# Expert and attention kernel: five result places, row adds spread over the steps, one normalisation moved to ScalarE

## What was changed

Results have five places instead of three; the two new ones lie in the memory that stages the rows of wide blocks, so ScalarE waits there for the two last results. Which pieces of the first round are loaded early is set by a table: in the first layer three of the first product and none of the second (the others get an index without the mark for "already there", and are sent once, with no wait), in the second layer all of them. In the attention GpSimd adds three blocks ahead of its steps and the others one a step, and the zero fills and the scaling of the gain come behind the first adds. The top two of the gate move from the end of VectorE's step to its begin. The normalisation for the second layer, (x - mean) * r on VectorE, becomes x * r + shift on ScalarE, with shift = -mean * r from VectorE. Hunks that only rename counters or share semaphores between stages are left out.

```diff
--- before.py
+++ after.py
@@ -39,6 +39,8 @@
 BEYOND = 65536.0
 LEAST = 96
 EARLY = 4096
+EARLY13 = (3, 4)
+EARLY2 = (0, 2)
 LN_EXP = "natural_log_exp_and_others"
 SILU = "silu_and_others"
 GELU = "gelu_and_others"
@@ -64,20 +66,35 @@
     return (P2 * r + k) % RING2
 
 
-def loads_before(place, per, nth, r, k):
+def transfers(early, nth, r, k):
+
+    return 2 + (r == 0 and k < early[nth])
+
+
+def loads_before(place, early, per, nth, r, k):
 
     at = place(nth, r, k)
-    return sum(3 if rr == 0 else 2 for n in range(nth + 1) for rr in range(r if n == nth else NR)
-               for kk in range(per) if place(n, rr, kk) == at)
+    return sum(transfers(early, n, rr, kk) for n in range(nth + 1)
+               for rr in range(r if n == nth else NR) for kk in range(per) if place(n, rr, kk) == at)
 
 
 def loaded13(nth, r, ab, k):
 
-    return 16 * (loads_before(place13, P13, nth, r, k) + ab + (2 if r == 0 else 1))
+    return 16 * (loads_before(place13, EARLY13, P13, nth, r, k) + ab
+                 + transfers(EARLY13, nth, r, k) - 1)
 
 
 def loaded2(nth, r, ab, k):
-    return 16 * (loads_before(place2, P2, nth, r, k) + ab + (2 if r == 0 else 1))
+    return 16 * (loads_before(place2, EARLY2, P2, nth, r, k) + ab + transfers(EARLY2, nth, r, k) - 1)
+
+
+def place_y(y):
+
+    return (0, 1, 2, 3, 4, 0)[y % 6]
+
+
+def puts_before(y):
+    return 2 * (y // 6) + y % 6 // 5 if place_y(y) == 0 else y // 6
 
 
 def sems(nc, es, stage, names):
@@ -157,7 +174,7 @@
         self.xst = [vbf(147456, NCH * 256), vbf(151552, NCH * 512)]
         self.h = vbf(159744, NF * 512)
         self.sil = [vbf(176128 + 1024 * i, 512) for i in range(3)]
-        self.yst = [vf32(179200 + 4096 * i, D) for i in range(3)]
+        self.yst = [vf32(at, D) for at in (179200, 183296, 187392, 151552, 155648)]
         self.xg = [vbf(191488 + 2048 * i, D) for i in range(6)]
         self.xg_all = vbf(191488, 6 * D)
 
...
@@ -530,10 +548,21 @@
                     from13.unsqueeze(2).broadcast_to((128, 2 * NR, P13)),
                     m.row13.unsqueeze(1).broadcast_to((128, 2 * NR, P13)),
                     ALU.add).then_inc(r.ready13, 1)
+    e13, e2 = EARLY13[nth], EARLY2[nth]
     v.tensor_tensor(m.idx2.rearrange("p (i c) -> p i c", c=P2),
                     from2.unsqueeze(2).broadcast_to((128, 2 * NR, P2)),
                     m.row13[:, 0:P2].unsqueeze(1).broadcast_to((128, 2 * NR, P2)),
                     ALU.add).then_inc(r.ready2, 1)
+    if e13 < P13:
+        v.wait_ge(r.ready13, 1)
+        v.scalar_tensor_tensor(m.idx13[:, e13:P13], cur[:, 0:1].broadcast_to((128, P13 - e13)),
+                               float(P13 * 128), m.row13[:, e13:P13], ALU.mult,
+                               ALU.add).then_inc(r.ready13, 1)
+    if e2 < P2:
+        v.wait_ge(r.ready2, 1)
+        v.scalar_tensor_tensor(m.idx2[:, e2:P2], cur[:, 0:1].broadcast_to((128, P2 - e2)),
+                               float(P2 * 128), m.row13[:, e2:P2], ALU.mult,
+                               ALU.add).then_inc(r.ready2, 1)
 
     width = m.width.rearrange("p (k j) -> p k j", j=8)
     v.tensor_tensor(fill_w, total, base_w, ALU.add).then_inc(r.rt, 1)
@@ -570,22 +599,18 @@
     g.wait_ge(r.gidx, 1)
     for n, st in enumerate(tiles_of(0, 0)):
         gather(g, m, n, st).then_inc(m.s_xg[n], 16)
-    g.wait_ge(r.ready13, 1)
-
-    def first13(k):
-        g.wait_ge(m.s_w13[place13(nth, 0, k)], loaded13(nth, 0, -1, k))
+    g.wait_ge(r.ready13, 1 + (EARLY13[nth] < P13))
+    for k in range(P13):
+        if k < EARLY13[nth]:
+            g.wait_ge(m.s_w13[place13(nth, 0, k)], loaded13(nth, 0, -1, k))
         piece13(g, m, nth, 0, 0, k).then_inc(m.s_w13[place13(nth, 0, k)], 16)
-
-    for k in range(P13 - 1):
-        first13(k)
-    if nth == 0:
-        early13(g, m, 0, P13 - 1).then_inc(m.s_w13[place13(0, 0, P13 - 1)], 16)
     for n, st in enumerate(tiles_of(0, 1)):
         gather(g, m, 2 + n, st).then_inc(m.s_xg[2 + n], 16)
-    if nth == 0:
-        for k in range(P2):
-            early2(g, m, 0, k).then_inc(m.s_w2[place2(0, 0, k)], 16)
-    first13(P13 - 1)
+    g.wait_ge(r.ready2, 1 + (EARLY2[nth] < P2))
+    for k in range(P2):
+        if k < EARLY2[nth]:
+            g.wait_ge(m.s_w2[place2(nth, 0, k)], loaded2(nth, 0, -1, k))
+        piece2(g, m, nth, 0, 0, k).then_inc(m.s_w2[place2(nth, 0, k)], 16)
 
 
 def first_stage(nc, es, m):
...
@@ -657,7 +682,7 @@
         count(m.pcol, [[1, 1]], 0, 1)
         g.memset(m.xg_all, 0.0).then_inc(m.s_xz, 1)
         g.wait_ge(s_x[11], 16)
-        for k in range(P13 - 1):
+        for k in range(EARLY13[0]):
             early13(g, m, 0, k).then_inc(m.s_w13[place13(0, 0, k)], 16)
         for b in range(NT):
             g.wait_ge(s_row[b], 16)
@@ -807,10 +832,10 @@
             y = y0 + n
             if nth == 1 and r + ab > 0 and n == 0:
                 for z in range(y0 - tiles(ab + 1), y0):
-                    g.wait_ge(m.s_put[z % 3], 16 * (z // 3 + 1))
+                    g.wait_ge(m.s_put[place_y(z)], 16 * (puts_before(z) + 1))
             g.wait_ge(m.s_ya, y + 1)
             g.wait_ge(m.s_yd, y + 1)
-            put(g, m, nth, y % 3, tiles_of(r, ab)[n]).then_inc(m.s_put[y % 3], 16)
+            put(g, m, nth, place_y(y), tiles_of(r, ab)[n]).then_inc(m.s_put[place_y(y)], 16)
 
         def after(block, chunks):
             g.wait_ge(m.s_p3, NF * block + chunks)
@@ -824,10 +849,6 @@
         if nth == 1:
             for i in range(NX1):
                 g.wait_ge(m.s_out[i], m.stored[i])
-        g.wait_ge(m.route[nth].ready2, 1)
-        for k in range(P2):
-            g.wait_ge(m.s_w2[place2(nth, 0, k)], loaded2(nth, 0, -1, k))
-            next2(0, k)
         for r in rows:
             ga = first + 2 * r
             gb = ga + 1
@@ -879,8 +900,8 @@
                     rows_of(r + 1, 1, n)
             for n in range(4):
                 result(r, 1, n)
-        for y in range(first_tile(first + 2 * NR) - 4, first_tile(first + 2 * NR)):
-            g.wait_ge(m.s_put[y % 3], 16 * (y // 3 + 1))
+        for y in range(first_tile(first + 2 * NR) - 5, first_tile(first + 2 * NR)):
+            g.wait_ge(m.s_put[place_y(y)], 16 * (puts_before(y) + 1))
 
     def tensor_program(t):
         if nth == 0:
@@ -973,6 +994,9 @@
         def keep(g, n):
             y = first_tile(g) + n
             a.wait_ge(m.s_tr, y + 1)
+            if g % 2 == 1 and g > 1 and n == 0:
+                for z in (y - 3, y - 4):
+                    a.wait_ge(m.s_put[place_y(z)], 16 * (puts_before(z) + 1))
             x = m.xst[g % 2].rearrange("p (c n) -> p c n", c=NCH)
             a.activation(x[:, :, n * 128:(n + 1) * 128],
                          m.psb[4 + y % 4].rearrange("p (c n) -> p c n", c=NCH),
@@ -997,9 +1021,9 @@
                 for n, st in enumerate(tiles_of(r, ab)):
                     y = first_tile(g) + n
                     a.wait_ge(m.s_yp, y + 1)
-                    if y >= 3:
-                        a.wait_ge(m.s_put[y % 3], 16 * (y // 3))
-                    a.activation(m.yst[y % 3][:, 0:512], ps[4 + 2 * (y % 2)], AF.Copy,
+                    if puts_before(y) > 0:
+                        a.wait_ge(m.s_put[place_y(y)], 16 * puts_before(y))
+                    a.activation(m.yst[place_y(y)][:, 0:512], ps[4 + 2 * (y % 2)], AF.Copy,
                                  scale=m.cs[:, st:st + 1]).then_inc(m.s_ya, 1)
 
     def vector_program(v):
@@ -1018,9 +1042,9 @@
                 for n, st in enumerate(tiles_of(r, ab)):
                     y = first_tile(g) + n
                     v.wait_ge(m.s_yp, y + 1)
-                    if y >= 3:
-                        v.wait_ge(m.s_put[y % 3], 16 * (y // 3))
-                    v.tensor_scalar(m.yst[y % 3][:, 512:1024], ps[5 + 2 * (y % 2)],
+                    if puts_before(y) > 0:
+                        v.wait_ge(m.s_put[place_y(y)], 16 * puts_before(y))
+                    v.tensor_scalar(m.yst[place_y(y)][:, 512:1024], ps[5 + 2 * (y % 2)],
                                     m.cs[:, st:st + 1], None, ALU.mult).then_inc(m.s_yd, 1)
 
     return {"gpsimd": gpsimd_program, "tensor": tensor_program, "scalar": scalar_program, "vector": vector_program}
...
@@ -1071,7 +1096,7 @@
             if slot[b] < 8:
                 sync.dma_start(out=m.x1[slot[b]], in_=m.d_x[of(b), :]).then_inc(s_x[b], 16)
         sync.wait_ge(m.s_yp, first_tile(2 * NR))
-        sync.wait_ge(m.s_put[2], 16 * (first_tile(2 * NR) // 3))
+        sync.wait_ge(m.s_put[2], 16 * NR)
         for b in range(NX1):
             if slot[b] >= 8:
                 sync.dma_start(out=m.x1[slot[b]], in_=m.d_x[of(b), :]).then_inc(s_x[b], 16)
@@ -1099,6 +1124,10 @@
             g.dma_start(out=m.x1[slot[b]], in_=m.d_yt[k * T + b * 128:k * T + (b + 1) * 128, :],
                         accum_op=ALU.add).then_inc(s_add[slot[b]], 16)
 
+        for b in range(3):
+            add_rows(b, 0)
+            if b > 0:
+                add_rows(b - 1, 1)
```

(82 more changed lines are left out.)

## The computation

```python
def _layernorm(x, axis=-1, eps=1e-5): ...            # (x - mean) / sqrt(var + eps)

def attn(x, W_q, W_k, gain, bias, log_mix, log_scale):
    A = causal_topk_adjacency(x, 8)                   # 8 nearest earlier rows by x.x
    score = where(A < 0.5, -1e9, (x W_q^T)(x W_k^T)^T / sqrt(32))
    msg = softmax(score) @ x
    blended = mix * x + (1.0 - mix) * msg
    return gelu(blended * gain + bias) * scale

def ffn(x, gate_w, w1, w2, w3):                       # 8 experts, each row uses its best two
    probs = softmax(x @ gate_w.T)
    weights, idx = top_k(probs, 2)                    # weights divided by their sum
    out_all = (silu(x @ w1.T) * (x @ w3.T)) @ w2.T    # for each expert, 1024 -> 2048 -> 1024
    return sum over the two experts of weight * out

# x: (8, 2048, 1024) float32
x = x + 0.5 * ffn(_layernorm(x), ...)
x = x + attn(_layernorm(x), ...)
x = x + 0.5 * ffn(_layernorm(x), ...)
```

## Where the time went without the edit

| | |
|---|---|
| time, median of 3 runs | 2026.54 us (2026.14 to 2122.53) |
| the profiled execution | 2018.72 us |
| its span, slowest core (core 1) | 2017.0 us |
| spans of the eight cores | 1975.7 to 2017.0 us |
| TensorE matmul busy | 1728.2 us (86%) |
| VectorE, ScalarE, GpSimd busy | 678.5, 600.7, 551.9 us |
| share of the DMA engines in slices of 40 | 0.9 to 1.0 at the start, 0.8 to 0.9 in the expert layers |
| longest groups of TensorE | L929 539.4, L936 536.8, L964 535.5 us |

### Profiler output for the unedited kernel

One profiled execution on the slowest core, in us unless ns is written; L12 is line 12 of the kernel. 1 busy time (PEld: TensorE's weight loads), 2 busy tenths in 40 slices (PEclk: granted clock), 3 DMA queues, 4 the chain that ended last, 5 costly groups with the idle time before them and its releaser, 6 DMA issues.

```text
span 2017.0 us, 32975 instructions; the slowest of 8 cores (1975.7 to 2017.0 us)
## 1 busy us (share of the span) xinstructions
PE 1728.2 (86%) x13850; PEld 1246.7 (62%) x13882; DVE 678.5 (34%) x1374; ACT 600.7 (30%) x1049; POOL 551.9 (27%) x494
## 2 busy tenths in 40 slices
PE   3369999999999998934778833999999999998997
PEld 3256777676777776713444412767776777776775
DVE  8612121222222221214987665222222222221222
ACT  4012222222222232213666530222222323222222
POOL 2222222221222221123433242222323223222321
PEclk9989999999999999967999865999999999999999
DMA  9999898988979798068451395889898989999941
GB/s 256 162 167 180 147 176 155 184 141 175 164 161 178 166 185 205 22 142 168 119 143 48 84 180 104 143 139 176 156 174 160 175 153 183 156 184 154 190 72 27
DMA packets 80708, 305.43 MB, mean 151 GB/s; under 512 B 30636, under 2 KB 30636, under 8 KB 69808
## 3 DMA queue, kind: packets, MB, share of 16 engines
q0 software_dynamic: 68464, 268.71, 74.2%
q1 hardware_dynamic: 12096, 34.61, 4.9%
HBM read 915.70 MB, written 67.11 MB: 487 GB/s over the span
## 4 chain that ended last, share of the span: by engine, by line
PE 72%; DVE 11%; DMA 9%; issue 2%; ACT 2%; POOL 2%; another core or an unknown queue 1%; SPq 0%; ACTq 0%; DVEq 0%; POOLq 0%
PE psc L964 24%; PE ps L929 22%; PE ps L936 21%; DMA arena<-yrows 3%; DMA y<-arena,sidx 2%; PE psc L905 2%; PE ps L1417 2%; DMA arena<-w,idx 1%; DVE arena L1187 1%; DMA yrows<-arena,sidx 1%; DVE att L1225 1%; DVE arena L1172 1%; DMA arena<-w 1%; DVE arena L447 1%
## 5 line engine op out<-in xcount | busy, mean ns | idle before, releaser
L929 PE MATMUL ps<-arena 128*128 128x0 bf16 x4096 | 539.4, 275 | 61.1 <-DVE arena L1016 31.9
L936 PE MATMUL ps<-arena 128*128 128x0 bf16 x4096 | 536.8, 274 | 0.0
L964 PE MATMUL psc<-arena 128*128 128x0 bf16 x3072 | 535.5, 336 | 0.3 <-issue 0.3
L1016 DVE TENSOR_TENSOR arena<-ps,arena 128x512 bf16<-128x512 f32 (+1 forms) x512 | 284.6, 558 | 708.6 <-PE ps L936 657.8
L929 PEld LDWEIGHTS ps<-arena 128*128 128x128 bf16 x4096 | 394.5, 99 | 122.9 <-DVE arena L1016 35.9
L936 PEld LDWEIGHTS ps<-arena 128*128 128x128 bf16 x4096 | 401.2, 99 | 52.5
L964 PEld LDWEIGHTS psc<-arena 128*128 128x128 bf16 x3072 | 259.6, 98 | 269.7 <-issue 1.3
L993 ACT ACTIVATE arena<-ps 128x512 bf16<-128x512 f32 (+1 forms) x512 | 249.2, 489 | 530.6 <-PE ps L929 493.7
L1023 DVE TENSOR_SCALAR arena<-psc,cs 128x512 f32<-128x512 f32 x96 | 72.1, 751 | 491.4 <-PE psc L964 454.3
L234 POOL DMA_INDIRECT arena<-w,idx x128 | 127.1, 993 | 403.0 <-PE ps L936 286.1
L1002 ACT ACTIVATE arena<-psc,cs 128x512 f32<-128x512 f32 x96 | 66.0, 687 | 529.0 <-PE psc L964 491.5
(11 more groups left out here) (242 smaller groups left out, 915.4 us busy)
## 6 DMA issues: line engine op xcount, KB each, us to landing
arena<-w POOLq DMA_DIRECT2D x12, 2048.0 KB
arena<-x SPq DMA_DIRECT2D x32, 512.0 KB, 11.4
arena<-yrows POOLq DMA_DIRECT2D x32, 512.0 KB, 8.4
xnrows<-arena SPq DMA_DIRECT2D x32, 256.0 KB, 13.1
y<-arena SPq DMA_DIRECT2D x16, 512.0 KB, 3.4
arena<-w,idx POOLq DMA_INDIRECT x192
arena<-xnrows,gidx POOLq DMA_INDIRECT x96
yrows<-arena,sidx POOLq DMA_INDIRECT x48
```

The source lines that it names most:

```text
L929: mm = t.matmul(pa[:, 0:cap].shape_from_register(shape(r, ab)), w[:, dc * 128:(dc + 1) * 128], x[:, dc * cap:(dc + 1) * cap].shape_from_re ...
L936: mm = t.matmul(pb[:, 0:cap].shape_from_register(shape(r, ab)), w[:, 1024 + dc * 128:1024 + (dc + 1) * 128], x[:, dc * cap:(dc + 1) * cap] ...
L964: mm = t.matmul(ps[4 + 2 * (y % 2) + half].shape_from_register(size), m.h[:, f * 512 + n * 128:f * 512 + (n + 1) * 128], m.w2[place2(nth, ...
L1016: v.tensor_tensor(m.h[:, c * 512:c * 512 + N], ps[2 * (n % 2) + 1][:, 0:N], m.sil[n % 3][:, 0:N], ALU.mult).then_inc(m.s_h, 1)
```

## On the chip

Run time went down by 3.2%.

The changed kernel takes 1956.8 us (median of 4 runs, 1953.4 to 1972.7) against 2026.5 us before. The ratio is 0.968 with a 95% interval of 0.961 to 0.975, so it is 3.2% faster: 70 us by the medians, 51 to 79 us by the interval. In some executions, whatever the kernel, the cores of one die or of both show a lower granted clock and take some per cent longer; every time of a kernel leaves them out, and stretches of single parts are read on cores 4 to 7, whose granted clock between 160 and 840 us was 0.98 to 1.00 in every profile. The forecast was 1981.5 us, 1962 to 2003.

The account below looks back on a forecast made before the run. Outside attention TensorE bounds the kernel; inside, the added rows, then a per-step chain through VectorE, ScalarE and GpSimd. Terms 14 + 10 + 13 + 9 = 46 us off 2026.5, 1 us given back: 1981.5 us, between 1962 and 2003.

Parts of the forecast that it names:

- the term for the result places: Both expert layers: five places remove most of VectorE's waits for a free result place, and TensorE's behind them; 10 us.
- The first round: Start of the first layer: one indexed transfer sent at once removes TensorE's 15.2 us wait for the fourth weight piece; 14 us.
- The adds: Start of the attention: adds spread over steps, zero fills behind the first, let the first blended row start 13 us sooner.
- The steps of the attention: Top two first: nothing in middle steps, 1.5 us in each of four later, 1 us in four earliest; 9 us.
- The slow side: ScalarE's wide-block staging waits 6 us for puts in 14 blocks, both layers: 84 us, ending at 2065; slower 0.04.

## Afterwards

### Why the prediction was wrong

The forecast was 1981.5 us with a range from 1962; measured was 1956.8 us. The direction was right, and each of the four parts gave a gain. The sum was too small, above all in the term for the result places, and within the attention the gain came in part from other steps than those named.

**The main cause.** The largest part of the gain comes from the five places, instead of three, in which tiles of results wait for their scatter to memory. With nothing else changed the kernel took 2009.0 us against 2030.9 (ratio 0.989, 0.985 to 0.994), and the expert layers were 14.1 and 13.2 us shorter, 27.3 us together, as means over cores 4 to 7. With everything but the places changed, the layers were 28.7 us longer than in the changed kernel. Before, one scatter of results issued while the DMA engines were full landed after 22.3 us; VectorE's next result pass waited 14.9 us for its place, and TensorE 12.3 us.

**The places: the step that failed.** The forecast took 10 us for the five places in both layers, because it counted only "a part" of TensorE's 31.9 us of waits for VectorE and one wait of 8.7 us for a scatter. The part was most of it: on cores 4 to 7 these waits were 28.2 us and fell to 7.3 with five places alone. VectorE's result pass had 23 to 61 us of waits for scatters on each core over both layers; the 8.7 us were those of one core in its first layer. The term's size was 27 us in the layers and 22 us in the kernel's time. The layers lose 27.3 us and the waits only 20.9; the matmuls' busy time is 6.2 us less over both layers, which fits the granted clock: in the middle of the two layers it was at 1.2 GHz instead of 2.4 for 27.3 us before and for 1.7 us with the places.

**The first round: too large.** The forecast took 14 of 15.2 us for a wait for the fourth weight piece. The wait did go, but with this part alone the first layer got only 9.6 us shorter and the kernel 2 to 12 us faster. TensorE's waits for weights fell by 11.2 us on cores 4 to 7 and not by the whole, since it then waits 6.8 us for the second product's pieces on core 6, and once up to 5.7 us for VectorE, whose cause inside that stretch was not isolated. The smaller volume (903.1 instead of 915.7 MB read) is there in that run too, so it is not what carries the rest.

**The adds: right.** The forecast took 13 us for adding three blocks first and the others one a step; the stretch from the layer's last result to the first blended row was 12.6 us shorter when this was done alone (60.6 against 73.2 us), and 10.9 us in the changed kernel. The first blended row had waited for adds of blocks that it does not need.

**The steps of the attention: near in the sum, half right in its parts.** The forecast took 9 us, measured were 9.5; its own items, 1.5 us in four later steps and 1 us in four early ones, add up to 10. That the sum came out has some luck in it. It expected nothing in the middle steps, since the next row's statistics already filled the time that VectorE waits for the Gelu. That wait was still 1.25 us in each of five middle steps, and with the gate's top two at the begin of the step it was gone: the top two alone are worth 16.0 us (239.8 to 223.8 us). The normalisation on ScalarE costs 4.8 us alone: as forecast, it stands in front of the copies that the maximum needs, but it takes 1.23 us and not the 1.06 of the Gelu. The gain in the earliest steps did not come: on core 6 the first three last 13.0, 14.2 and 13.4 us before and 13.3, 14.3 and 13.4 after, while the next two fall from 15.2 and 16.8 to 14.2 and 14.9, and the late wide ones from 18.5, 19.5 and 20.4 to 16.8, 17.8 and 18.8 us.

**The slow side: did not come.** The forecast's rival was that staging a wide block's rows would wait for the last scatters of results, 6 us in each of 14 blocks, 84 us in all. With the change ScalarE does wait there, but seldom: 4.1 us on core 1, 11.4 us on core 2, 6.4 us on core 3 and 8.6 us on core 6 over the whole kernel, and none is named on the other four.

**What stays open.** The parts make 27 + 10 + 13 + 9 = 59 us by the stretches (the first three done alone, the last in the changed kernel), while the medians differ by 70 us (51 to 79 by the interval). The spans recorded for 18 executions of the kernel before and 6 of the changed one show where a good part of the rest lies. The average over the eight cores is 2006.8 us before and 1942.8 us changed, 64 us less, and the slowest core stands 23.1 us above that average before and 13.1 us after, by the medians. So the slowest core gained about 10 us more than the average one. That this is so because long waits which strike different cores by chance are gone is argued and not shown; with five places alone the slowest core still stands 18.8 us above. The stretches come from one profile of each kernel, and they do not add up exactly: on cores 4 to 7 the two layers are 36.9 us shorter by the two parts done alone, and 30.5 us in the changed kernel. The same code scatters by about 7 us between profiles there. The profiled execution of the changed kernel is 16 us slower than its median; on its slowest core, core 5, TensorE waits once 12.7 us for the staging of the second layer's first rows.

### What to carry to other kernels

When one place too few makes a pass wait for a transfer, add up the waits by what they wait for, over all cores and all layers, before pricing the place; here one line said 8.7 us and the cores had 23 to 61. Look for an instruction late in a step for which another engine waits, and try its position before moving work: placing the gate's top two first was worth 16.0 us, while handing a pass from VectorE to ScalarE cost 4.8 us, because ScalarE had the chain at that point and VectorE was idle. Give a pass to the engine that is idle at that point of the step, and not to the one with the lower sum of busy time.

### What the runs showed of the hardware

How long a scatter of a full 128-row tile takes to land went with the load of the DMA engines. On core 6 of the kernel before, one issued at 757.0 us landed after 22.3 us, and the two issued at 860.0 and 866.9 us, near the layer's end, after 3.3 and 3.4 us. The two stretches (window; busy us and instructions of PE, PEld, DVE, ACT, POOL; granted clock; share of the DMA engines; GB/s):

```profile
757.00:780.00 23.00, 11.56 (x121) 8.11 (x119) 2.08 (x3) 1.97 (x4) 2.97 (x3) 0.81 0.97 262
...
859.00:870.00 11.00, 11.00 (x53) 5.00 (x51) 0.90 (x2) 0.78 (x2) 1.99 (x2) 1.00 0.24 98
```

VectorE's normalisation took 0.80 us where it began ahead of GpSimd's addition and 2.84 us where it began behind it. In the kernel before, on core 1 (timeline: start, us, instruction):

```profile
1085.12 0.80 DVE L1209 TENSOR_SCALAR arena<-arena,mv,rs 128x1024 bf16<-128x1024 f32 x1
...
1085.39 2.73 POOL L1124 TENSOR_TENSOR arena<-arena 128x1024 f32<-128x1024 f32 x1
1085.84 2.84 DVE L1219 TENSOR_SCALAR arena<-arena,mv,rs 128x1024 bf16<-128x1024 f32 x1
```

Both VectorE passes have the same form. The second starts 0.45 us behind GpSimd's addition and ends at 1088.68 us, 0.56 us after it. On core 6 this second pass (L1219) takes 0.80 to 2.90 us over its sixteen steps, with a median of 2.83. The Trainium skill, "SBUF — State Buffer", section "Who interferes with whom", has a rule for this: a pass of VectorE in one of its two-port modes and a GpSimd instruction exclude each other for a whole instruction, and the one that issued second blocks fully. The trace agrees in this pair. The same section says of ScalarE that it never waits on anyone; the normalisation took 1.23 to 1.24 us there in all of its sixteen passes on core 6, which agrees; in one of the steps with the normalisation alone moved, the pass ran from 1085.58 to 1086.81 us, wholly beside an addition of GpSimd from 1084.00 to 1086.83 us. It was still the wrong place for it: the 2 us that GpSimd cost VectorE fell into time in which VectorE was idle.
